# A clamp as a reduction over pairs, and weight loads in pieces of 128 KB, in a two-stack transformer kernel

### Which function is being tuned?

```
# per core: x is [256, 128]; stack = six layers; the memory part in between is untouched
x = x + 0.5 * stack(layernorm(x))
x = x + memory(layernorm(x))            # 64-state recurrence over 256 steps
x = x + 0.5 * stack(layernorm(x))

# one layer of stack
q, k, v = split(shift_tokens(x) @ Wqkv)          # 16 heads of 64
q = q / max(norm(q), 1e-12) * q_scale            # the clamp is this max
k = k / max(norm(k), 1e-12) * k_scale
x = local_attention(rotary(q), rotary(k), v) @ Wo + x      # windows of 32
x = (a * gelu(gate)) @ W2 + b2 + x               # a, gate = ln(shift_tokens(x)) @ W1 + b1
```

### What does the change do?

The clamp becomes a max-reduction over pairs of sum and floor, where the floors are written once at the start; the factor 2^20 moves into the logarithm's scale. The loads of the q, k, v and output weights go out as four pieces of 32 partitions each, w1 as two of 64, in another order and behind waits on TensorE's progress in the slot.

```diff
-        ssq = act_sb("ssq", [128, GROUPS, 2, GROUP_HEADS])
-        clamped = act_sb("clamped", [128, GROUPS, 2 * GROUP_HEADS, 2])
+        ssq = sb("ssq", [128, GROUPS, 2, GROUP_HEADS, 2])
+        clamped = act_sb("clamped", [128, GROUPS, 2 * GROUP_HEADS])
...
+            dve.memset(ssq[:, :, :, :, 1], NORM_FLOOR).then_inc(setup, 1)
...
-                dve.tensor_reduce(ssq[:, u, kind, :], sq[:, n % 2, :].rearrange("p (h d) -> p h d", d=HEAD_DIM), AX.X, ALU.add).then_inc(ssq_done, 1)
+                dve.tensor_reduce(ssq[:, u, kind, :, 0], sq[:, n % 2, :].rearrange("p (h d) -> p h d", d=HEAD_DIM), AX.X, ALU.add).then_inc(ssq_done, 1)
...
-                sums = ssq[:, u, :, :].rearrange("p k h -> p (k h)")
+                with_floor = ssq[:, u, :, :, :].rearrange("p k h t -> p (k h) t")
                 wait(dve, log_done, count(2, s - 1, u))
-                dve.tensor_scalar(clamped[:, u, :, 0], sums, NORM_FLOOR, LN_SHIFT, ALU.max, ALU.mult).then_inc(clamp_done, 1)
+                dve.tensor_reduce(clamped[:, u, :], with_floor, AX.X, ALU.max).then_inc(clamp_done, 1)
...
-                act.activation(nlog[:, u, :], clamped[:, u, :, 0], ACT.Ln).then_inc(log_done, 1)
+                act.activation(nlog[:, u, :], clamped[:, u, :], ACT.Ln, scale=LN_SHIFT).then_inc(log_done, 1)
...
-            def load_part(layer, kind, landed):
+            def load_part(layer, kind, landed, pieces=range(4)):
...
-                sp.dma_start(wqkv[:, layer % 2, cols], w_qkv[layer % LAYERS, :, cols]).then_inc(landed[layer % 2], 16)
+                for n in pieces:
+                    sp.dma_start(wqkv[quarter(n), layer % 2, cols], w_qkv[layer % LAYERS, quarter(n), cols]).then_inc(landed[layer % 2], 16)
...
+                    later = j == 1 and layer + 2 < stacks * LAYERS
+                    after = j == 0 and 1 <= layer < stacks * LAYERS - 1
+                    feed = j == 1 and layer + 1 < stacks * LAYERS
+                    if after:
+                        load_part(layer + 1, "k", k_in, (0,))
                     if later:
                         load_scales(layer + 2)
-                        load_part(layer + 2, "q", q_in)
+                    if project:
+                        sp.wait_ge(proj_full, count(6, project, 0))
+                    if after:
+                        load_part(layer + 1, "k", k_in, (1,))
+                    if later:
+                        load_part(layer + 2, "q", q_in, (0,))
+                    if attend is not None:
+                        sp.wait_ge(o_full, count(2, attend, 0))
+                    if after:
+                        load_part(layer + 1, "k", k_in, (2,))
+                    if later:
+                        load_part(layer + 2, "q", q_in, (1,))
                     if project:
                         place_values(project, 0)
+                    if attend is not None:
+                        sp.wait_ge(o_full, count(2, attend, 1))
+                    if after:
+                        load_part(layer + 1, "k", k_in, (3,))
+                        load_part(layer + 1, "v", val_in, (0,))
+                    if later:
+                        load_part(layer + 2, "q", q_in, (2,))
                     if project:
                         place_values(project, 1)
+                    if attend is not None:
+                        sp.wait_ge(ot_full, count(2, attend, 1))
+                    if after:
+                        load_part(layer + 1, "v", val_in, (1,))
+                    if later:
+                        load_part(layer + 2, "q", q_in, (3,))
+                    if attend is not None:
+                        sp.wait_ge(f_full, count(4, attend, 0))
+                    if after:
+                        load_part(layer + 1, "v", val_in, (2, 3))
+                    if feed:
+                        load_ffn_in(layer + 1, 0)
...
```

More of the change, by code:

```diff
@@ L29 @@
 VALUES = HEAD_DIM + 1
+PIECE = 32
 WINDOWS = SEQ // WINDOW
@@ L946, in load_scales, with quarter, load_wo, load_ffn_in @@
                 sp.dma_start(scale_in[:, layer % 2, :, :], scales[layer % LAYERS]).then_inc(scale_at[layer % 2], 16)
-            def load_part(layer, kind, landed):
+            def quarter(n):
+                return slice(PIECE * n, PIECE * n + PIECE)
+            def load_part(layer, kind, landed, pieces=range(4)):
                 wait(sp, proj_full, count(6, HALVES * (layer - 2) + 1, 5))
                 cols = slice(INNER * "qkv".index(kind), INNER * "qkv".index(kind) + INNER)
-                sp.dma_start(wqkv[:, layer % 2, cols], w_qkv[layer % LAYERS, :, cols]).then_inc(landed[layer % 2], 16)
-            def load_wo(layer):
+                for n in pieces:
+                    sp.dma_start(wqkv[quarter(n), layer % 2, cols], w_qkv[layer % LAYERS, quarter(n), cols]).then_inc(landed[layer % 2], 16)
+            def load_wo(layer, pieces=range(4)):
                 wait(sp, f_full, count(4, HALVES * (layer - 2) + 1, 0))
-                sp.dma_start(wo[:, layer % 2, :, :], w_o[layer % LAYERS].rearrange("(c p) n -> p c n", p=128)).then_inc(wo_in[layer % 2], 16)
-            def load_ffn(layer):
+                source = w_o[layer % LAYERS].rearrange("(c p) n -> p c n", p=128)
+                for n in pieces:
+                    sp.dma_start(wo[quarter(n), layer % 2, :, :], source[quarter(n), :, :]).then_inc(wo_in[layer % 2], 16)
+            def load_ffn_in(layer, half):
                 p = layer % 2
                 wait(sp, x_ready, 2 * (HALVES * (layer - 2) + 2))
-                sp.dma_start(w1[:, p, :], w_1[layer % LAYERS]).then_inc(ffn_in[p], 16)
+                rows = slice(64 * half, 64 * half + 64)
+                sp.dma_start(w1[rows, p, :], w_1[layer % LAYERS, rows, :]).then_inc(ffn_in[p], 16)
+            def load_ffn_out(layer):
+                p = layer % 2
+                wait(sp, x_ready, 2 * (HALVES * (layer - 2) + 2))
                 sp.dma_start(w2[:, p, 0:2, :], w_2[layer % LAYERS, 0:256, :].rearrange("(c p) n -> p c n", p=128)).then_inc(ffn_in[p], 16)
@@ L985, in _ @@
             sp.dma_start(const[:, MASK0:], consts[:, MASK0:]).then_inc(mask_in, 16)
-            sp.wait_ge(setup, 5)
+            sp.wait_ge(setup, 6)
             place_values(0, 0)
@@ L991, in _ @@
             place_values(0, 1)
-            load_ffn(0)
+            load_ffn_in(0, 0)
+            load_ffn_in(0, 1)
+            load_ffn_out(0)
             load_part(1, "k", k_in)
@@ L1017, in _ @@
                     layer, _, j = place(attend) if attend is not None else (stacks * LAYERS, 0, 0)
-                    if j == 0 and 1 <= layer < stacks * LAYERS - 1:
-                        load_wo(layer + 1)
-                    if j == 1 and layer + 2 < stacks * LAYERS:
-                        load_scales(layer + 2)
-                        load_part(layer + 2, "q", q_in)
+                    later = j == 1 and layer + 2 < stacks * LAYERS
+                    after = j == 0 and 1 <= layer < stacks * LAYERS - 1
@@ L1023, in _ @@
+                    if attend is not None:
[4 more added lines that the diff above has]
+                        load_part(layer + 2, "q", q_in, (1,))
                     if project:
                         place_values(project, 0)
-                    if j == 0 and 1 <= layer < stacks * LAYERS - 1:
-                        load_part(layer + 1, "v", val_in)
@@ L1027, in _ @@
-                    if j == 1 and layer + 1 < stacks * LAYERS:
-                        load_ffn(layer + 1)
+                    if attend is not None:
[5 more added lines that the diff above has]
+                        load_part(layer + 2, "q", q_in, (2,))
                     if project:
@@ L1030, in _ @@
                         place_values(project, 1)
-                    if j == 1 and layer + 2 < stacks * LAYERS:
-                        load_part(layer + 2, "k", k_in)
+                    if attend is not None:
+                        sp.wait_ge(ot_full, count(2, attend, 1))
+                    if after:
+                        load_part(layer + 1, "v", val_in, (1,))
+                    if later:
+                        load_part(layer + 2, "q", q_in, (3,))
+                    if attend is not None:
+                        sp.wait_ge(f_full, count(4, attend, 0))
@@ new lines, in _ @@
+                    if after:
+                        load_part(layer + 1, "v", val_in, (2, 3))
+                    if feed:
+                        load_ffn_in(layer + 1, 0)
+                    if attend is not None:
+                        sp.wait_ge(f_full, count(4, attend, 1))
+                    if after:
+                        load_wo(layer + 1, (0, 1))
+                    if feed:
+                        load_ffn_in(layer + 1, 1)
+                    if attend is not None:
+                        sp.wait_ge(f_full, count(4, attend, 2))
@@ L1033, in _ @@
+                    if after:
+                        load_wo(layer + 1, (2, 3))
+                    if feed:
```

(13 more changed lines are left out.)

### What did one profiled run look like?

The page is one execution under the profiler, slowest core; times in us unless marked ns, Lnnn a source line. Parts: engine busy times, 40 slices in busy tenths (PEclk is TensorE's granted clock), DMA queues, the critical chain, the costliest instruction groups (busy, mean ns, idle before and its releaser), DMA issues.

```text
span 793.7 us, 25639 instructions; the slowest of 8 cores (784.1 to 793.7 us)
## 1 busy us (share of the span) xinstructions
PE 671.0 (85%) x9009; PEld 485.7 (61%) x9009; DVE 584.3 (74%) x2607; ACT 562.2 (71%) x1748; POOL 407.6 (51%) x755
## 2 busy tenths in 40 slices
PE   5699999999998977877877777787889999999997
PEld 2366666666666656655655665654666666666666
DVE  5466777667774499999999999955667777666772
ACT  3377887777786556777777777744787877777883
POOL 4455666666666434334334334415656566656650
PEclk9799999999999955555555555557999999999999
DMA  5734454435355010100100100002335363534220
GB/s 152 201 99 137 109 137 109 137 108 140 111 140 153 1 61 2 55 27 28 55 27 29 54 28 28 1 1 62 105 100 142 100 170 84 162 83 129 73 61 8
DMA packets 48180, 67.62 MB, mean 85 GB/s; under 512 B 9770, under 2 KB 28326, under 8 KB 48052
## 3 DMA queue, kind: packets, MB, share of 16 engines
q1 hardware_dynamic: 48052, 65.98, 29.7%
HBM read 41.73 MB, written 0.26 MB: 53 GB/s over the span
## 4 chain that ended last, share of the span: by engine, by line
DVE 36%; PE 31%; issue 15%; ACT 14%; SPq 1%; DMA 1%; POOL 1%; DVEq 0%; ACTq 0%; POOLq 0%
PE bank_p L1083 9%; DVE fac L565 9%; DVE poly L561 5%; PE bank_o L1155 4%; DVE res L596 4%; DVE ssq L1473 3%; ACT q L1325 3%; DVE prod L1465 2%; PE bank_t L1083 2%; DVE poly L555 2%; DVE res L631 2%; DVE clamped L1479 2%; PE bank_o L730 2%; ACT gl L1365 2%; PE bank_m L1187 2%
## 5 line engine op out<-in xcount | busy, mean ns | idle before, releaser
L730 PE MATMUL bank_o<-terms,ones 128*128 128x28 f32 x482 | 150.9, 404 | 50.8 <-POOL terms L890 50.5
L730 PEld LDWEIGHTS bank_o<-terms,ones 128*128 128x128 f32 x482 | 120.6, 311 | 85.3 <-POOL terms L890 80.5
L1083 PE MATMUL bank_p<-wqkv,xs 128*128 128x512 f32 x240 | 128.0, 632 | 5.2 <-DVE xs L1550 2.9
L890 POOL TENSOR_TENSOR terms<-fac 128x12 f32<-128x12 f32 x254 | 55.3, 218 | 134.3 <-DVE fac L565 129.1
L1622 POOL TENSOR_TENSOR diff<-diff,rnorm 128x512 f32<-128x512 f32 x48 | 50.0, 1043 | 110.5 <-DVE diff L1494 110.5
L1473 DVE TENSOR_REDUCE ssq<-sq 128x8 f32<-128x512 f32 x96 | 63.1, 677 | 59.0 <-ACT sq L1296 59.0
L1296 ACT ACTIVATE sq<-bank_p 128x512 f32<-128x512 f32 x96 | 54.9, 599 | 56.9 <-PE bank_p L1083 31.6
L1643 POOL TENSOR_TENSOR turned<-prod 128x512 f32<-128x512 f32 x72 | 90.7, 1274 | 3.2 <-DVE prod L1465 3.2
L772 ACT ACTIVATE res<-res 128x1 f32<-128x1 f32 x256 | 51.9, 203 | 41.9 <-DVE res L596 13.2
L779 ACT ACTIVATE w_now<-arg 128x6 f32<-128x6 f32 x256 | 53.2, 208 | 25.1 <-DVE arg L659 8.8
L1083 PEld LDWEIGHTS bank_p<-wqkv,xs 128*128 128x128 f32 x240 | 40.9, 195 | 38.4 <-issue 19.6
(11 more groups left out here) (248 smaller groups left out, 1639.7 us busy)
## 6 DMA issues: line engine op xcount, KB each, us to landing
v<-v_rows SPq DMA_DIRECT2D x360, 65.0 KB
wqkv<-in_w_qkv SPq DMA_DIRECT2D x36, 512.0 KB, 4.5
v<-gram_rows SPq DMA_DIRECT2D x14, 512.0 KB
wo<-in_w_o SPq DMA_DIRECT2D x12, 512.0 KB, 5.1
w<-in_w SPq DMA_DIRECT2D x12, 341.0 KB
scale_in<-in_scales SPq DMA_DIRECT2D x12, 128.0 KB, 2.5
w<-in_w SPq DMA_DIRECT2D x12, 128.0 KB
w<-in_w SPq DMA_DIRECT2D x12, 42.5 KB
```

The costliest lines, as they stand in the source:

```text
L730: pe.matmul(bank_o[t % 2][:, 0:ROW], (g.f2_ones if border else g.ones)[:, :], g.terms[:, t, :], start=True, stop=True).then_inc(coef_full, 1)
L890: made = pool.tensor_tensor(places, g.fac[:, t + 2, ANSWERS].unsqueeze(1).unsqueeze(1).to_broadcast([128, 3, 2, 2]), g.fac[:, t + 2, 0:FAC ...
L1083: pe.matmul(fill_bank[i][:, :], xs[:, HALF * j:HALF * j + HALF], wqkv[:, p, at:at + GROUP], start=True, stop=True).then_inc(proj_full, 1)
```

### What were the times without the change?

| | |
|---|---|
| time, median of 3 runs | 801.64 us (799.72 to 804.28) |
| profiled execution, its own time | 795.46 us |
| its span, slowest core | 793.7 us |
| PE, DVE, ACT, POOL busy | 85%, 74%, 71%, 51% |
| q1, the queue of all loads and copies: share of the 16 DMA engines | 29.7% |
| L1479 (clamp) in stretches 30 to 280, 280 to 560, 560 to 780 us | 8.90, 1.82, 10.31 us busy |
| granted TensorE clock in the same stretches | 0.97, 0.53, 0.99 |

### What was expected?

The prediction took one dependent chain over TensorE, VectorE and ScalarE, in slots of about 20 us, as the bound; 801.6 - 8 (clamp) + 2 (added issues) = 795.6 us, stated as 795.5 us, range 787 to 804 us.

### Did it help?

Faster: a run takes 2.4% less time than it did.

| | before | after |
|---|---|---|
| time, median of 4 runs each on one chip | 800.68 us (799.37 to 804.28) | 779.21 us (778.44 to 781.26) |
| ratio | | 0.9756 (0.9716 to 0.9796) |
| span of the profiled execution, slowest core | 793.7 us | 776.9 us |
| fastest core of it | 784.1 us | 773.3 us |

The change took 2.4% off, outside the range of 787 to 804 us. Line L1479 (clamp) is now L1535, L1155 (attention product) L1210, L1123 (scores) L1178, L952 (weight loads) L958.

A forecast was written before the change was run, and what follows sets the result against it.

The forecast's parts named there:

- The clamp waits inside the instruction, and the pool is beside it: Clamp in the six-layer stacks' slots: its spread of 0.132 to 1.266 us means an inner wait, with the pool engine working beside it.
- The shorter clamp takes 11.4 us of VectorE's busy time and 8 us of the kernel's: 48 clamps in the two stacks: 21.0 us busy falls to 9.6 us; 0.35 us gained on each of 24 streams, 8 us.
- In the steady slots the weights land well before use, so the finer pieces change nothing there: Weight loads in the stacks' steady slots: transfers land well before use, so four issues per 512 KB load change nothing.
- 2 us more in the prologue, for the added issues: Prologue: some 20 more issues, 0.565 us each in the median, stand ahead of tables and first value copies; 2 us charged.
- the case against: Even slots: value columns go out last and land late; TensorE waits 1.5 us in ten slots, 15 us back, about 810 us.

### Why the kernel got 2.4% faster, and where the prediction missed

**The main cause is the weight loads, the smaller one the clamp.** With the new pieces and places of the loads but the old clamp, the kernel was 1.1% faster than before (ratio 0.9891, 0.9856 to 0.9927); with the new clamp but the old loads it was 0.6% faster (0.9944, 0.9913 to 0.9975). Together they made 2.4% (0.9756, on another chip), somewhat more than the two in a row (0.9944 x 0.9891 = 0.9836). So how much falls to each depends on which comes first: put in last, the loads are worth 1.9% (0.9756 / 0.9944) and the clamp 1.4% (0.9756 / 0.9891), with two chips compared. In the mean span of the 8 cores of one execution each, the loads take off 7.8 or 9.9 us and the clamp 2.9 or 5.0 us of 12.8 us.

**How the loads slow the kernel before.** While the whole loads of 512 KB and the value copies are in flight, TensorE stops in the middle of rows of matmuls that wait for no semaphore (a stall, below), 5.0 us in all on a mean core in the rows of attention scores and products, where that can be seen. Each of these 55 stalls on the 8 cores ends 1.21 to 1.59 us after the end of a 16 KB packet of TensorE's instruction queue, and they all lie multiples of 256 instructions apart (give or take one), where one such packet holds 256 of them. With the new clamp and the same issues in the same places, but one row in each load from the third layer on, the stalls fell to 0.3 us and the time to 0.979 of before. That the stalls come from the loads' bytes is shown.

That they go through late instructions rests on the times and places of the packets, which fit in every stall. The packets themselves last no longer before (1.13 us in the mean) than after (1.19 us); what is late is their start. In the 2 us ahead of the 55 packets behind a stall, loads and copies took 96% of the DMA engines' time in the mean; ahead of the other packets from 40 us on it was 46%. At the one such border where all 8 cores stalled, the packet started 2.4 to 4.0 us after TensorE had passed the border before; in the changed kernel it started 0.9 to 1.7 us after that, with the one-row loads 1.0 to 2.0 us, and no core stalled. How the DMA engines choose between the queues is open. The Trainium skill ("Runtime: NRT & Kernel Launch", section Instruction fetch mechanics) says that instructions come in 16 KiB blocks through a DMA queue of the engine's own, and that crossing a block is "mostly hidden". The size agrees with the trace, 72 packets and 1.18 MB on q8; but in this kernel, with whole loads ahead of the packet, the crossing showed 55 times on the 8 cores, for 5.0 us of a core in all.

**Size and place each do a part.** With the new clamp, which alone gave 0.9944, pieces of 128 KB in the old places gave 0.9880 of before, and whole loads in the new places 0.9850; the change has both and 0.9756. Pieces alone cut the stalls from 7.2 to 1.1 us, but four issues now stand in the queue where one stood, and the value copies behind them came late for the attention product: TensorE sat idle for 6.6 us ahead of that product on a mean core, against 0.2 us with the whole change. New places alone keep the copies in time, but leave 3.2 us of stalls.

**Point by point.**

- *The clamp waits inside the instruction, and the pool is beside it.* Right. All 30 clamps of core 0 that took over 0.2 us end with a pool instruction. A maximum over two operands in SBUF in the changed kernel, in place of the reduction, waited just the same (0.482 us in the median, and the kernel took 0.9861 of before, against 0.9756 with the reduction), while the reduction takes 0.186 us whatever the pool does. That agrees with the Trainium skill ("SBUF — State Buffer", section Who interferes with whom): VectorE and GpSimd share a pair of ports, which a `tensor_scalar` in its two-port mode and an instruction with two SBUF inputs contend for, and a `tensor_reduce` on trn2 doesn't.
- *The shorter clamp takes 11.4 us of VectorE's busy time and 8 us of the kernel's.* The busy time was right in kind and short in size: 22.87 us over the whole span became 8.04 us. (The 21.0 us left out the first 30 us.) The time was put too high: alone, the clamp saved 0.56%, 4.5 us. The undisturbed slot, the lower quartile of a core's 20 slots of the layer loop, went from 19.12 to 18.94 us and so gave back 0.18 us, not 0.35 us. Why not more was not tested; TensorE is busy for 17.8 us of such a slot and VectorE for 13.6 us. For the whole change this error goes the other way, so it isn't what missed.
- *In the steady slots the weights land well before use, so the finer pieces change nothing there.* This is the step that failed: a term put at nothing, where the new loads alone gave 1.1% and took the stalls from 5.0 to 0.2 us for a core. It looked only at whether each weight lands before its own use. What the loads delay is other traffic: the instructions of TensorE and, with pieces in the old places, the value copies. The long slots stood in the trace of before as single slots of 20.4 and 21.6 us among slots of 19.12 us, and the prediction didn't ask why they differ. With the whole change the excess over the undisturbed slot fell from 8.0 to 1.4 us in 20 slots, and 1.7 us more went in the first stack's last slot.
- *2 us more in the prologue, for the added issues.* Right as far as it can be seen: the first residual addition came at 44.3 us in the mean of the cores, after 41.9 us before, but single cores lie between 38.5 and 46.2 us.
- *The value columns of the weights could land late and cost 15 us (the case against).* It did not come. The only matmuls of the slowest core that waited for the q, k and v weights stand in the prologue, at 11.5 and 13.9 us, for 0.82 and 0.48 us.
- *Left out: the slowest core.* The stalls add up differently on each core. The slowest core of the profiled execution was 5.9 us above the mean before (793.7 against 787.8 us) and 1.9 us after (776.9 against 775.0 us). Of 16.8 us in span, 4.0 us come from there.

The forecast had the direction right, and the mechanism of the clamp; most of the gain came by a path that it had put at nothing.

The accounting of the mean core, 787.8 to 775.0 us: prologue +2.4, 20 slots of 0.19 us less -3.7, their excess -6.6, the last slot of the first stack -1.7, the stretch with the memory part and the start of the second stack -3.2, rest +0.1: -12.7 us in sum. The stretch of -3.2 us was not taken apart; it was 309.0 us before, 306.6 us with the clamp alone and 308.2 us with the loads alone.

### What carries over to other kernels?

Measure the undisturbed length of a repeated stage first, then ask of each longer one what stopped: idle of TensorE within a row of matmuls that no semaphore divides, with "issue" beside it, points outside the program. If the instructions at which it stops lie multiples of one number apart, and the same on every core, look at the instruction queue's packets and at what the DMA engines do ahead of them; large loads in flight are the first suspect. A load that lands in time for its own use can still cost time, so send it in pieces between the steps of the slot, and behind the small copies that the next step waits for, since pieces in one lump in front of them only change one wait into another. A tiny VectorE instruction whose duration varies tenfold and whose ends fall on those of pool instructions should be tried as a reduction, which has neither a second input nor a scalar.

### What did the runs show of the hardware?

A stop of TensorE in the middle of a row of matmuls can be followed by a loss larger than itself, by TensorE's clock. In the slot of 21.56 us before, the scores stopped for 0.63 us. In 73.2 to 76.2 us the granted clock was 0.55, near the lower level (1.2 of 2.4 GHz), where the next slot had 1.00 in the same place. TensorE in 69.3 to 73.5 us (timeline), and the two windows, with the columns of the slots above:

```profile
69.34 0.77 PE L1123 MATMUL bank_s<-k,q 64*32 64x32 f32 x56
70.74 0.32 PE L1123 MATMUL bank_s<-k,q 64*32 64x64 f32 x8 [0.63 <-issue]
...
73.31 1.08 PE L1083 MATMUL bank_p<-wqkv,xs 128*128 128x512 f32 x1 [0.61 <-DVE xs L1550]
```

```profile
73.20:76.20 3.00, 2.89 (x4) 1.04 (x4) 0.06 (x1) 1.69 (x4) 0.78 (x2) 0.55 0.84 259
94.00:97.00 3.00, 3.00 (x72) 1.60 (x71) 0.62 (x2) 2.58 (x5) 1.54 (x2) 1.00 0.54 169
```

Four projection matmuls took 3.64 us there and 1.98 us one slot later, and the slot was 2.44 us longer than an undisturbed one. In the 8 cores of the kernel before, the clock fell to its lower level four times within the 20 full slots of a core and three times in the last slot of the first stack, each time 1.4 to 2.8 us after such a stop had ended; the four full slots were 21.6 to 23.2 us long. After the change it never fell in these slots. The other 48 stops had no fall within 3 us behind them, and with the new loads and the old clamp it fell once without a counted stop before it. That the stop brings the clock down is thus inferred from the order; no run tested it.

A second surprise: with the new clamp and the old loads, these stops of TensorE grew from 5.0 to 7.2 us in the mean core. One execution of each stands behind this, so it may be chance; it would explain why the two halves of the change bring more together than one after the other.
